# The one-hot's constants, two vectors and the node chain's tile in PSUM instead of SBUF

### What is the reference?

```python
# layer 0
msg = relu(concat([x[src], edge_attr], -1) @ W_msg + b_msg)
mean_msg = segment_sum(msg, dst) / maximum(counts, 1)
h = layer_norm(concat([x, mean_msg], -1) @ W_upd + b_upd) * gamma + beta
x1 = layer_norm(x + relu(h + x))
# layer 1
h = gelu(layer_norm(x1) * ln1_g + ln1_b)
agg = segment_sum((h @ W_conv)[src] * dinv[src] * dinv[dst], dst)   # with self loops
f = layer_norm(x1 + agg + b_conv) * ln2_g + ln2_b
out = layer_norm(x1 + x1 + gelu(gelu(f @ W1 + b1) @ W2 + b2))
```

### Which lines change?

The window positions that the one-hot compares with, and one row-wide vector for each layer (the gain of layer 1's first norm; the bias of the convolution), are copied once per layer into a PSUM tile and read from there. In layer 0 `h` becomes a PSUM tile: both products are accumulated in turn in it, the norms' intermediates and the GELU's input and output stay in it, and `ps_x`, `ps_a`, `nrm` and `g` go; the product of the next batch waits until `u` is made. In layer 1 the last GELU writes back to PSUM, and `ps_t` and `ps_z` become one tile. The diff, cut:

```diff
-        def edge_stages(layer, ph, sem, se):
+        def edge_stages(layer, ph, sem, se, win_at):
...
-                dve.tensor_tensor(hot[:, k % 4], spread(at, [P, J, WINDOW]), spread(win[:].unsqueeze(1), [P, J, WINDOW]),
+                dve.tensor_tensor(hot[:, k % 4], spread(at, [P, J, WINDOW]), spread(win_at.unsqueeze(1), [P, J, WINDOW]),
                                   ALU.is_equal).then_inc(hot_ok, 1)
...
-            h = sb(L + "h", [P, J, D], F32, ph)
-            nrm = sb(L + "nrm", [P, J, D], F32, ph)
-            g = sb(L + "g", [P, J, D], F32, ph)
-            ps_x = ps(L + "ps_x", [P, J, D], ph)
-            ps_a = ps(L + "ps_a", [P, J, D], ph)
+            h = ps(L + "h", [P, J, D], ph)
...
             def product_x(i, k):
-                st.reuse(pe, c["mx"], i, k, 1, 2)
+                st.reuse(pe, c["u"], i, k, 1)
                 for j in range(J):
-                    last = pe.matmul(ps_x[0:part, j, :], xT[:, j, 0:part], wu[:, 0, :], start=True, stop=True)
+                    last = pe.matmul(h[0:part, j, :], xT[:, j, 0:part], wu[:, 0, :], start=True, stop=True)
...
-                    last = dve.scalar_tensor_tensor(h[0:part, j, :], ps_a[0:part, j, :], ic[0:part, j:j + 1],
+                    last = dve.scalar_tensor_tensor(h[0:part, j, :], h[0:part, j, :], ic[0:part, j:j + 1],
                                                     xw[0:part, j, :], ALU.mult, ALU.add)
...
-                    last = dve.scalar_tensor_tensor(nrm[0:part, j, :], x1[0:part, j, :], mv[0:part, j, 0:1],
-                                                    bcv[0:part, G1, :], ALU.subtract, ALU.mult)
+                    last = dve.scalar_tensor_tensor(h[0:part, j, :], x1[0:part, j, :], mv[0:part, j, 0:1],
+                                                    gain_at[0:part, :], ALU.subtract, ALU.mult)
...
-                act.activation(g[0:part], nrm[0:part], ACT.Gelu).then_inc(c["gelu"], 1)
+                act.activation(h[0:part], h[0:part], ACT.Gelu).then_inc(c["gelu"], 1)
...
-            ps_t = ps(L + "ps_t", [P, J, P], ph)
-            ps_o = ps_z
+            ps_t = ps_o = ps_z
...
-                dve.tensor_tensor(z[0:part], x1[0:part], spread(bcv[0:part, BCV:BCV + 1, :], [part, J, D]),
+                dve.tensor_tensor(z[0:part], x1[0:part], spread(bias_at[0:part].unsqueeze(1), [part, J, D]),
...
-                act.activation(f[0:part], ps_o[0:part], ACT.Gelu).then_inc(e["f"], 1)
+                act.activation(ps_o[0:part], ps_o[0:part], ACT.Gelu).then_inc(e["f"], 1)
...
-                dve.scalar_tensor_tensor(f[0:part], x1[0:part], 2.0, f[0:part], ALU.mult, ALU.add).then_inc(e["s"], 1)
+                dve.scalar_tensor_tensor(f[0:part], x1[0:part], 2.0, ps_o[0:part], ALU.mult, ALU.add).then_inc(e["s"], 1)
...
+        def beside_psum(layer, done, win_at, vector_at):
+            copies = 0
+            if win_at is not None:
+                dve.tensor_copy(win_at, win[:]).then_inc(done, 1)
+                copies += 1
+            if vector_at is not None:
+                dve.tensor_copy(vector_at, bcv[:, (G1, BCV)[layer], :]).then_inc(done, 1)
+                copies += 1
+            dve.wait_ge(done, copies)
...
         def together(layer):
+                fixed, fixed_ok = ps(sem.name + "fixed", [P, WINDOW + D], ph), sem("fixed_ok")
+                win_at, vector_at = fixed[:, 0:WINDOW], fixed[:, WINDOW:WINDOW + D]
...
                     @block.vector
                     def _(_):
+                        beside_psum(layer, fixed_ok, win_at, vector_at)
                         run_together(dve, stages["dve"], nodes["dve"])
```

More of the change, by code:

```diff
@@ L703, in scaled, with node_stages_0 @@
             return last
-        def node_stages_0(ph, sem, st, summed):
+        def node_stages_0(ph, sem, st, summed, gain_at):
             L = sem.name
@@ L767, in with_bias @@
                 st.reuse(dve, c["h"], i, k, 1)
-                dve.tensor_tensor(xw[0:part], ps_x[0:part], spread(bcv[0:part, BU:BU + 1, :], [part, J, D]),
+                dve.tensor_tensor(xw[0:part], h[0:part], spread(bcv[0:part, BU:BU + 1, :], [part, J, D]),
                                   ALU.add).then_inc(c["xw"], 1)
@@ L783, in product_sums @@
                 for j in range(J):
-                    last = pe.matmul(ps_x[0:part, 0, j:j + 1], counts[:, j, :], ones_row[:, 0:1], start=True, stop=True)
+                    last = pe.matmul(ps_t[0:part, 0, j:j + 1], counts[:, j, :], ones_row[:, 0:1], start=True, stop=True)
                 last.then_inc(c["cnt"], 1)
                 pe.wait_ge(c["aS"], st.done(i, k))
-                st.reuse(pe, c["h"], i, k, 1)
                 for j in range(J):
-                    last = pe.matmul(ps_a[0:part, j, :], aS[:, j, 0:part], wu[:, 1, :], start=True, stop=True)
+                    last = pe.matmul(h[0:part, j, :], aS[:, j, 0:part], wu[:, 1, :], start=True, stop=True)
                 last.then_inc(c["pa"], 1)
@@ L796, in update @@
                 st.reuse(dve, c["dinv"], i, k, 1, 4)
-                dve.tensor_scalar(dd[0:part, 1, :], ps_x[0:part, 0, 0:J], 1.0, None, ALU.max).then_inc(c["mx"], 1)
-                dve.tensor_copy(dd[0:part, 2, :], ps_x[0:part, 0, 0:J]).then_inc(c["mx"], 1)
+                dve.tensor_scalar(dd[0:part, 1, :], ps_t[0:part, 0, 0:J], 1.0, None, ALU.max).then_inc(c["mx"], 1)
+                dve.tensor_copy(dd[0:part, 2, :], ps_t[0:part, 0, 0:J]).then_inc(c["mx"], 1)
                 dve.wait_ge(c["mx"], st.done(i, k, 2))
@@ L803, in update @@
                 dve.wait_ge(c["pa"], st.done(i, k))
-                if not st.first(i, k, 1):
-                    dve.wait_ge(c["x1"], st.done(i, k - 1))
                 for j in range(J):
-                    last = dve.scalar_tensor_tensor(h[0:part, j, :], ps_a[0:part, j, :], ic[0:part, j:j + 1],
+                    last = dve.scalar_tensor_tensor(h[0:part, j, :], h[0:part, j, :], ic[0:part, j:j + 1],
                                                     xw[0:part, j, :], ALU.mult, ALU.add)
@@ L866, in second_norm @@
                 inverse(st, norm[2], c["nrm"], i, k)
-                st.reuse(dve, c["gelu"], i, k, 1)
                 for j in range(J):
-                    last = dve.scalar_tensor_tensor(nrm[0:part, j, :], x1[0:part, j, :], mv[0:part, j, 0:1],
-                                                    bcv[0:part, G1, :], ALU.subtract, ALU.mult)
+                    last = dve.scalar_tensor_tensor(h[0:part, j, :], x1[0:part, j, :], mv[0:part, j, 0:1],
+                                                    gain_at[0:part, :], ALU.subtract, ALU.mult)
                 last.then_inc(c["ng"], 1)
@@ L873, in second_norm @@
                 for j in range(J):
-                    last = dve.scalar_tensor_tensor(nrm[0:part, j, :], nrm[0:part, j, :], rs[0:part, j:j + 1],
+                    last = dve.scalar_tensor_tensor(h[0:part, j, :], h[0:part, j, :], rs[0:part, j:j + 1],
                                                     bcv[0:part, B1, :], ALU.mult, ALU.add)
@@ L884, in gelu @@
                 part = part_of(i, k)
-                st.reuse(act, c["u"], i, k, 1)
                 act.wait_ge(c["nrm"], st.done(i, k))
-                act.activation(g[0:part], nrm[0:part], ACT.Gelu).then_inc(c["gelu"], 1)
+                act.activation(h[0:part], h[0:part], ACT.Gelu).then_inc(c["gelu"], 1)
                 preload(ACT.Sqrt)
@@ L897, in scale_u @@
                 at = dinv[0:part, bass.ds(st.item(i, k), 1), :].rearrange("p a j -> p (a j)").unsqueeze(2)
-                dve.tensor_tensor(u[0:part], g[0:part], spread(at, [part, J, D]), ALU.mult).then_inc(c["u"], 1)
+                dve.tensor_tensor(u[0:part], h[0:part], spread(at, [part, J, D]), ALU.mult).then_inc(c["u"], 1)
             def store_u(i, k):
@@ L929, in node_stages_0, with node_stages_1 @@
                             (7, first_norm), (9, second_norm), (10, inverse_count), (11, scale_u)]}, ended
-        def node_stages_1(ph, sem, st, summed):
+        def node_stages_1(ph, sem, st, summed, bias_at):
             L = sem.name
@@ L974, in conv @@
                 pe.wait_ge(e["aS"], st.done(i, k))
-                st.reuse(pe, e["f"], i, k, 1)
+                st.reuse(pe, e["s"], i, k, 1)
                 for j in range(J):
@@ L1045, in gelu_down @@
                 act.wait_ge(e["down"], st.done(i, k))
-                st.reuse(act, e["o"], i, k, 1)
-                act.activation(f[0:part], ps_o[0:part], ACT.Gelu).then_inc(e["f"], 1)
+                act.activation(ps_o[0:part], ps_o[0:part], ACT.Gelu).then_inc(e["f"], 1)
                 preload(ACT.Sqrt)
@@ L1089, in windows_reset, with node_part @@
             dve.tensor_copy(base_i[:], least[0:1, :]).then_inc(done, 1)
-        def node_part(layer, ph, sem, st, summed):
+        def node_part(layer, ph, sem, st, summed, vector_at):
             if layer == 0:
-                return node_stages_0(ph, sem, st, summed) + (lambda: None, lambda: None)
```

(19 more changed lines are left out.)

### What did one profiled run look like?

How to read it: one execution, slowest core, us unless ns; L and a number is a source line. 1 busy time by engine, 2 the same in 40 slices (tenths; PEclk the granted TensorE clock), 3 DMA queues, 4 the chain that set the end, 5 groups by cost and what they waited for, 6 DMA issues and landing times. The chain is left out here.

```text
span 4114.7 us, 58807 instructions
## 1 busy us (share of the span) xinstructions
PE 2425.2 (59%) x15151; PEld 2169.3 (53%) x15151; DVE 1434.1 (35%) x5192; ACT 908.7 (22%) x2191; POOL 3042.4 (74%) x3141
## 2 busy tenths in 40 slices
PE   6666766676666666766635545555454545454545
PEld 5665666666666656666634444444444444444444
DVE  4444445444544444454421222222222222222222
ACT  2333333333333333333311111111111111111111
POOL 4777777777777777777757777777777777777774
PEclk8787788778778778787855655565565556555656
DMA  5333433343344334433312222222222222222221
GB/s 193 108 106 113 121 111 106 113 126 109 103 121 124 106 111 121 114 106 114 108 48 55 62 57 57 57 62 56 57 57 62 57 56 57 62 56 57 57 62 42
DMA packets 184292, 356.80 MB, mean 87 GB/s; under 512 B 59246, under 2 KB 61305, under 8 KB 184136
## 3 DMA queue, kind: packets, MB, share of 16 engines
q0 software_dynamic: 100096, 205.20, 19.7%
q1 hardware_dynamic: 81498, 147.76, 11.0%
q10 hardware_dynamic: 2542, 2.39, 0.2%
HBM read 329.51 MB, written 25.60 MB: 86 GB/s over the span
## 5 line engine op out<-in xcount | busy, mean ns | idle before, releaser
L533 POOL DMA_INDIRECT both_got<-table,both_idx x3128 | 3017.8, 965 | 1018.9 <-issue 939.2
L592 PE MATMUL both_window<-both_hot,both_got 128*128 128x64 f32 x3128 | 693.0, 397 | 974.8 <-issue 621.4
L592 PEld LDWEIGHTS both_window<-both_hot,both_got 128*128 128x128 f32 x3128 | 639.5, 303 | 1046.7 <-issue 740.0
L618 DVE TENSOR_TENSOR sums<-both_window,sums 128x64 f32 x782 | 175.5, 224 | 1637.9 <-PE both_window L592 1477.8
L592 PE MATMUL both_window<-both_hot,both_msg 128*128 128x64 f32 x3128 | 462.1, 298 | 226.8 <-issue 145.8
L592 PEld LDWEIGHTS both_window<-both_hot,both_msg 128*128 128x128 f32 x3128 | 443.6, 219 | 251.9 <-issue 162.5
L611 DVE TENSOR_TENSOR both_msg<-both_ps_p,both_got 128x512 f32<-128x512 f32 x391 | 269.4, 689 | 801.6 <-DMA both_got<-table,both_idx 404.2
L578 PE MATMUL both_ps_p<-wm,both_eaT 128*128 128x128 f32 x3128 | 489.4, 308 | 0.0
L571 PE MATMUL both_ps_e<-ident,both_ea 128*128 128x128 f32 x1564 | 291.2, 316 | 330.4 <-DMA both_ea<-in_edge_attr 303.1
L578 PEld LDWEIGHTS both_ps_p<-wm,both_eaT 128*128 128x128 f32 x3128 | 456.5, 224 | 0.0
L565 ACT ACTIVATE both_msg<-both_msg 128x512 f32<-128x512 f32 x391 | 246.2, 630 | 924.5 <-DVE both_msg L611 923.2
(11 more groups left out here) (123 smaller groups left out, 1672.6 us busy)
## 6 DMA issues: line engine op xcount, KB each, us to landing
both_ea<-in_edge_attr SPq DMA_DIRECT2D x390, 256.0 KB
both_got<-table,both_idx POOLq DMA_INDIRECT x3128, 2.5
xb<-in_x SPq DMA_DIRECT2D x24, 256.0 KB, 6.0
table<-tb SPq DMA_DIRECT2D x24, 256.0 KB, 4.0
both_xb<-in_x SPq DMA_DIRECT2D x24, 256.0 KB
x_dram<-both_x SPq DMA_DIRECT2D x24, 256.0 KB
table<-both_u SPq DMA_DIRECT2D x24, 256.0 KB
both_x<-x_dram SPq DMA_DIRECT2D x24, 256.0 KB
```

What stands on the lines that cost most here:

```text
L533: pool.indirect_dma_start(out=got[:, s, j, :], out_offset=None, in_=table, in_offset=bass.IndirectOffsetOnAxis(ap=idx[:, s, j:j + 1], axis ...
L592: last = pe.matmul(win_sum[k % 2], rows, hot[:, k % 4, j, :], start=(j == 0), stop=(j == J - 1))
L618: dve.tensor_tensor(to, win_sum[k % 2], to, ALU.add).then_inc(flushed, 1)
```

### How long did it take before?

| | |
|---|---|
| median of three runs | 4128.98 us |
| the profiled execution's span | 4114.7 us |
| GpSimd (POOL) busy | 3042.4 us, 74% |
| TensorE matmul (PE) busy | 2425.2 us, 59% |
| VectorE (DVE) busy | 1434.1 us, 35% |
| ScalarE (ACT) busy | 908.7 us, 22% |
| VectorE busy from 150 to 2200 us (layer 0) | 936.39 of 2050 us |
| VectorE busy from 2300 to 4000 us (layer 1) | 379.76 of 1700 us |
| PE clock granted in these two stretches, share of full speed | 0.78, 0.58 |

### What was predicted before the run?

GpSimd's 3128 successive gathers were taken to bound both layers. Removing their waits was to save 37 us in layer 1 and 28 us in layer 0, 65 in all, taken as 62: 4067 us, range 4050 to 4100.

### Faster or slower?

The edit saved 1.6% of the run time.

The changed kernel takes 4060.83 us (median of five runs, 4057.62 to 4062.93); the kernel before, run beside it, takes 4128.01 us (4123.41 to 4131.23). The ratio is 0.984 with a 95% interval of 0.9828 to 0.9852: 67 us less.

A forecast was written before the change was run, and what follows sets the result against it.

The forecast's parts named there:

- What bounds the kernel: GpSimd in both layers: 3128 gathers follow one another almost without waiting, so time is their number times their period.
- The main cause: Gathers starting inside a one-hot reading two SBUF tiles take 1.11 us, not 0.94; one SBUF input fewer ends the wait.
- The sum: Gathers on GpSimd: 24 ns too much each in layer 1 (37 us), some 18 in layer 0 (28 us), 65 us in all.
- new waits on indices and on landed rows: At the gathers, a few us of the 65 us gain may come back as such waits, so 62 us was taken.
- VectorE's own times: VectorE instructions should keep their times, as the add reading PSUM is no slower; two copies per layer cost under 1 us each.
- The way to the other side: Layer 0's single PSUM tile delays TensorE 3 us in each of 24 batches: 72 us, 4140 us; unlikely, slower overall 0.04.

### Why was the prediction right?

The prediction was 4067 us in a range of 4050 to 4100; 4060.83 us was measured.

**What bounds the kernel.** It said that 3128 gathers on GpSimd, one behind the other, set the time. That held: GpSimd's idle time before the gathers was 1018.9 us before the change and 1018.0 after, its busy time fell by 58.0 us and the span by 59.0. An extra one-hot per group, 323 us of VectorE with one of its inputs in PSUM, left the time where it was (4051.03 us, 66.0 us below the kernel before on the same chip).

**The main cause.** It said that a gather waits to read its indices while a VectorE instruction reads two SBUF tiles, and that one input in PSUM ends the wait. This is what made the kernel faster: 385 gathers took longer than the rest, by 66.0 us in all (their stretch), before the change, and 15 by 1.3 us after it. With the one-hot's constants put back into SBUF and nothing else, the stretch was 47.2 us and the kernel lost two thirds of the gain (4095.81 us, 21.2 us below the kernel before on the same chip instead of 67); with the node chain and the two vectors back in SBUF instead, the stretch was 23.4 us and it lost the other third (4073.85 us, 43.2 us below). Two kernels with the same extra one-hot, apart only in where its constants lie, took 4063.35 us (SBUF) and 4051.03 us (PSUM); their stretches differ by 13 us, their times by 12.3. That it is the index column that the gather waits for is inferred: no run changes where the indices lie.

The Trainium skill, "SBUF — State Buffer", section "Who interferes with whom", says that a VectorE instruction with two SBUF inputs contends with a GpSimd instruction that reads SBUF, since the second input comes through the read interface that they share. The traces agree: before the change the message add, with one input in PSUM and one in SBUF, was running at the start of 101 gathers and still 0.15 us later, and stretched none.

The Trainium skill, "SBUF — State Buffer", section "SBUF: two separate sides", says that whichever of the two starts first keeps the ports for its whole instruction and the other blocks. The traces agree for VectorE's side: all 573 gathers that started 0.06 us or more into a one-hot with both inputs in SBUF, with 0.16 us or more of it still to run, waited for its end, and of 157 that had started before the one-hot, by at most 0.13 us, 9 were stretched. For the gather's side they do not, and the measurement decides: a gather of 0.94 us that came first made a one-hot take at most 0.50 us instead of 0.42, so it keeps the port only for a moment. By the records' starts the order is blurred by some 0.05 us: a gather that started 0.04 us before an add of 0.67 us was the one that waited, and took 1.53 us.

**The sum.** It took 24 ns too much per gather in layer 1 and 18 ns in layer 0, 37 and 28 us, 65 in all. The records give 38.2 and 27.8 us of stretching before the change. Layer 0's mean of 962 ns was taken by difference and so holds 228 gathers of layer 1 that lie outside the 1700 us read for that layer; it did no harm, as layer 0's own mean is 961 ns. The term that was off is the next one: of the 65 us it held back 3 us for new waits on indices and on landed rows. None came. GpSimd's waits with a named cause were 42.5 us before and 42.1 after from 300 to 2100 us, and 3.3 and 3.7 us from 2300 to 4000 us, and the timed gain is 67 us. The other 2 us by which 67 passes 65 are within what the runs of one kernel differ by.

**Between the two traces the gain looks smaller, 59 us.** The changed kernel's profiled execution had undisturbed gathers of 945.8 ns with a period of 1.2507 us, against 943.7 ns and 1.2484 us before: 2.3 ns in each of 3128 gathers, or 7 us. It does not come from the tiles in PSUM: the four other kernels, which have them in part or in whole, had 943.5 to 943.6 ns and 1.2483 us. What it comes from stays open; the timed runs, taken side by side, carry the verdict.

**VectorE's own times.** It said that they would stay. That step missed by a little, off the path: the scaling by mean and root of layer 0, which now reads `h` from PSUM, takes 404 ns instead of 363 for 128 columns, some 4 us over 100 of them. Most others stayed (the add of 512 columns 678 for 671 ns, the message add 690 for 689). Its reason, that the message add is not slower than adds that read SBUF alone, held only roughly: before the change it took 689 ns, and layer 0's three node operations of 512 columns with both inputs in SBUF 671 to 694.

**The way to the other side.** It priced a TensorE held up by the node chain's single tile at 72 us and thought it unlikely. TensorE sat idle at no product of `x` in the changed kernel (0.0 us before any of them from 300 to 2100 us), so the wait for `u` cost nothing.

### What carries over to other kernels?

Where GpSimd issues indirect DMAs without a pause, look at the spread of their durations and not only at the mean: a sharp floor with a tail above it, and VectorE instructions with two SBUF inputs at the tail, is time on the bounding engine that moving one operand to PSUM gives back. Price it by meetings, not by instructions: only a VectorE instruction that is running when the gather starts costs, and it costs what is left of it 0.13 us later, so an instruction that runs in step with the gathers can cost 36 us in one layer, and the same one 0.34 us later in the group only 4. VectorE's own busy time says nothing about it.

### What did the runs show of the hardware?

The layer-0 scaling `tensor_scalar` (128 columns, float32, one SBUF tile in, SBUF out) also stretched gathers, although it has one tensor input: in the kernel with only the window constants in PSUM, where it reads SBUF, it was running 0.13 us after the start of 23 gathers, and 8 of them were stretched (5 of 23 before the change); in the changed kernel, where it reads `h` from PSUM, it was there 24 times, and none was. It was also faster from SBUF. The groups by line from 300 to 2100 us, of before and of after:

```profile
L701 DVE TENSOR_SCALAR both_x<-both_h,both_n_mv,both_n_rs 128x128 f32<-128x128 f32 x92 | 25.7, 363 | 4.3 <-DVE both_n_rs L689 4.3
```

```profile
L701 DVE TENSOR_SCALAR both_x<-both_h,both_n_mv,both_n_rs 128x128 f32<-128x128 f32 x92 | 31.4, 404 | 4.3 <-DVE both_n_rs L689 4.3
```

The Trainium skill, "VectorE: DVE Perf Modes", section "Mode 2×_2P — use both read ports for one tensor", says that `tensor_scalar` from SBUF to SBUF can use both read ports for its one tensor, which an operand in PSUM forbids. Both numbers point that way, though no run here isolates it. What remains after the change is small: in layer 1, where these instructions still read and write SBUF, 7 of 46 were at a stretched gather, 0.6 us in all.
